# Expert dispatch of a one-core decoder kernel: 32 indirect scatters replaced by 32 indirect row gathers

### What does this kernel compute?

```python
T = B * S                                  # 1024 tokens, E = 32, K = 4, CAP = 128
flat = hidden_states.reshape(T, D)
scores = jax.nn.sigmoid(flat @ gate_w.T)
topk_idx, topk_w = route_tokens(scores, bias_corr)
e_flat = topk_idx.reshape(-1)
oh = jax.nn.one_hot(e_flat, E, dtype=jnp.int32)
pos = jnp.take_along_axis(jnp.cumsum(oh, axis=0) - 1, e_flat[:, None], axis=1)[:, 0]
tok = jnp.repeat(jnp.arange(T), K)
valid = pos < CAP
xe = jnp.zeros((E, CAP, D), flat.dtype).at[e_flat, pos].set(flat[tok], mode='drop')
h = relu2(jnp.einsum('ecd,ehd->ech', xe, up_w))
ye = jnp.einsum('ech,edh->ecd', h, down_w)
gathered = ye[e_flat, jnp.minimum(pos, CAP - 1)]
gathered = jnp.where(valid[:, None], gathered, 0.0) * topk_w.reshape(-1)[:, None]
routed = gathered.reshape(T, K, D).sum(axis=1).reshape(B, S, D)
shared = relu2(hidden_states @ shared_up_w.T) @ shared_down_w.T
return routed + shared
```

### Which lines change?

The token of each place is found on the chip, and the experts' tiles are gathered from a copy of the normed tokens in HBM. VectorE writes two one-hot factors in 16 bits for each token and choice: over the places (`c_at`) and over the experts, times the token's number (`c_tok`). TensorE sums their 32 products in one bank (`pe_c_invert`); an empty place gets token 0. GpSimd then gathers the 128 rows of each expert straight into the ring. The zero fill, the reloads and the bounds checks are gone. SP stores the normed tokens and the experts' results. On TensorE the shared expert's first down product comes ahead of the positions of half 1, and the two halves of the inverse stand around the first part of the second up product. Some semaphores are shared by more waits than before.

```diff
-            if s == BATCH + 2:
-                pool_c_scatter(g, range(HALF))
...
         def pe_c_pos(pe, half):
...
-                pe.wait_ge(T.qT, 2 * BATCH)
-            out = bank[5][:, 0:HALF * EXPERTS].rearrange("p (b e) -> p b e", b=HALF)
+                pe.wait_ge(T.pt, BLOCKS)
+            out = bank[2][:, 0:HALF * EXPERTS].rearrange("p (b e) -> p b e", b=HALF)
...
+        def pe_c_invert(pe, half):
+            if half == 0:
+                pe.wait_ge(T.pt, BLOCKS)
+            for n in range(HALF * TOPK * half, HALF * TOPK * (half + 1)):
+                if n % 4 == 0:
+                    pe.wait_ge(C.at, half + 1 + n + 4)
+                mm = pe.matmul(bank[3][:, 0:EXPERTS], c_at[:, n, :], c_tok[:, n, :],
+                               start=(n == 0), stop=(n == BATCH * TOPK - 1))
+            mm.then_inc(C.inv, 1)
...
         def pe_x_transpose(pe, e):
-            if e % 2 == 0:
-                pe.wait_ge(x_in[e // 2 % 4], 16 * (e // RING + 1))
+            pe.wait_ge(x_in[e % RING], 16 * (e // RING + 1))
...
         def dve_c_choose(v, half):
...
+            v.tensor_tensor(k4(c_tok[:, HALF * TOPK * half:HALF * TOPK * (half + 1), :]), k4(c_oh),
+                            tok_id[:, tiles].unsqueeze(2).unsqueeze(3).to_broadcast(full4), ALU.mult)\
+             .then_inc(C.at, 1)
...
         def dve_c_place(v, half):
...
-            done(v, v.tensor_scalar(bk(c_drop[:]), bk(c_p4[:]), float(CAP), SKIP, ALU.is_ge, ALU.mult),
-                 v.scalar_tensor_tensor(out=bk(c_row[:]), in0=bk(c_idxf[:]), scalar=float(CAP), in1=bk(c_p4[:]),
-                                        op0=ALU.mult, op1=ALU.add),
-                 v.tensor_scalar(bk(c_pc[:]), bk(c_p4[:]), float(CAP - 1), None, ALU.min))
-            v.tensor_tensor(bk(c_srow[:, tiles, :]), bk(c_row[:]), bk(c_drop[:]), ALU.add).then_inc(C.srow, 1)
+            for n in range(HALF * TOPK):
+                v.tensor_scalar(c_at[:, HALF * TOPK * half + n, :], iota_s[:, :], bk(c_p4[:])[:, n:n + 1], None,
+                                ALU.is_equal).then_inc(C.at, 1)
+            done(v, v.tensor_scalar(bk(c_pc[:]), bk(c_p4[:]), float(CAP - 1), None, ALU.min))
...
+        def dve_c_slots(v):
+            v.wait_ge(C.inv, 2)
+            v.tensor_copy(c_slot[:, :], bank[3][:, 0:EXPERTS]).then_inc(C.idx, 1)
...
-        def pool_c_scatter(g, tiles):
-            g.wait_ge(C.srow, tiles[-1] // HALF + 1)
-            if tiles[0] == 0:
-                g.wait_ge(C.zeroed, 16 * 4)
-            for b in tiles:
-                for k in range(TOPK):
-                    g.indirect_dma_start(xe_dram, bass.IndirectOffsetOnAxis(ap=c_srow[:, b, k:k + 1], axis=0),
-                                         h3[:, b, :], None, bounds_check=EXPERTS * CAP - 1, oob_is_err=False)\
-                     .then_inc(C.scat, 16)
+        def pool_x_gather(g):
+            g.wait_ge(C.idx, 1)
+            g.wait_ge(C.hst, 16 * BATCH)
+            for e in range(EXPERTS):
+                if e >= RING:
+                    g.wait_ge(C.xT, e - RING + 1)
+                g.indirect_dma_start(e_x[:, e % RING, :], None, h_dram,
+                                     bass.IndirectOffsetOnAxis(ap=c_slot[:, e:e + 1], axis=0))\
+                 .then_inc(x_in[e % RING], 16)
...
@block.sync
-            for i in range(4):
-                n = EXPERTS * CAP // 4
-                sp.dma_start(xe_dram[i * n:(i + 1) * n, :].rearrange("(p r) d -> p (r d)", p=P),
-                             zrow[:, :].unsqueeze(1).to_broadcast([P, n * D // P // 1024, 1024])
-                             ).then_inc(C.zeroed, 16)
...
+            def keep_h(tiles):
+                for b in tiles:
+                    sp.wait_ge(LN4.h, b + 1)
+                    sp.dma_start(h_dram[b * P:(b + 1) * P, :], h3[:, b, :]).then_inc(C.hst, 16)
...
+            load_experts(0)
+            sp.wait_ge(A.y, PAIRS)
+            load_experts(1)
+            keep_h(range(BATCH - 3))
+            sp.wait_ge(T.S, GROUPS * BATCH)
+            load_experts(2)
+            keep_h(range(BATCH - 3, BATCH))
+            sp.wait_ge(C.grow, 2)
+            load_experts(3)
             for q in range(EXPERTS // 2):
+                sp.wait_ge(C.ye, 2 * (q + 1))
                 at = 2 * q % RING
-                if q >= 4:
-                    sp.wait_ge(C.xT, 2 * (q - 3))
-                sp.dma_start(e_x[:, at:at + 2, :], xe_dram[2 * q * CAP:2 * (q + 1) * CAP, :]
-                             .rearrange("(i p) d -> p i d", p=P)).then_inc(x_in[q % 4], 16)
+                sp.dma_start(ye_dram[2 * q * CAP:2 * (q + 1) * CAP, :].rearrange("(i p) d -> p i d", p=P),
+                             e_y[:, at:at + 2, :]).then_inc(e_out[q % 4], 16)
...
@block.gpsimd
-            pool_c_scatter(g, range(HALF, BATCH))
-            for q in range(EXPERTS // 2):
-                g.wait_ge(C.ye, 2 * (q + 1))
-                at = 2 * q % RING
-                g.dma_start(ye_dram[2 * q * CAP:2 * (q + 1) * CAP, :].rearrange("(i p) d -> p i d", p=P),
-                            e_y[:, at:at + 2, :]).then_inc(e_out[q % 4], 16)
+            pool_x_gather(g)
...
@block.tensor
             pe_c_up(pe, 0)
+            pe_c_down(pe, range(HALF))
             pe_c_pos(pe, 1)
-            pe.wait_ge(C.placed, 2)
-            pe_c_down(pe, range(HALF))
-            pe_c_up(pe, 1)
+            pe_c_invert(pe, 0)
+            pe_c_up(pe, 1, range(SC // 2))
+            pe_c_invert(pe, 1)
+            pe_c_up(pe, 1, range(SC // 2, SC))
             pe_c_down(pe, range(HALF, BATCH))
             pe.wait_ge(C.rel, 2 * SC)
+            pe.wait_ge(C.idx, 1)
```

More of the change, by code:

```diff
@@ L45 @@
 NEG_BIG = -1e38
-SKIP = 8192.0
 ATT_SCALE = HD ** -0.5
@@ L93, in build @@
         lower_g = sb("lower_g", [P, EGROUPS, EGROUPS])
+        iota_s = sb("iota_s", [P, CAP])
+        tok_id = sb("tok_id", [P, BATCH])
         scratch = sb("scratch", [P, 36 * 256])
@@ L136, in build @@
         bank = [ctx.enter_context(nc.psum_tensor(f"bank{i}", [P, 512], F32)) for i in range(8)]
-        ld = sems("ld", "first x w0 w1 kv0 rows l1 moe")
-        cst = sems("cst", "ident small vones wfb")
+        ld = sems("ld", "first x w0 w1 kv0 rows l1")
+        cst = sems("cst", "ident vones")
         qs = sems("qw", "scale i b T row diag evacT evacrow")
@@ L197, in dve_quant @@
             v.tensor_scalar(z.q[:, b % 2, :], z.i[:, :], -ROUND, None, ALU.add).then_inc(z.sem.q, 1)
-        A = sems("a", "hT hTs F I V Q G U tf ti tv tg av b4 fix zero st z tz r gg u2 y res init4")
+        A = sems("a", "hT hTs F I V Q G U tf ti tv tg av b4 step st z tz r gg u2 y res")
         take = views(scratch)
@@ L299, in dve_a @@
                 v.scalar_tensor_tensor(out=a_b4[:, c, ::SEQ], in0=a_tf[:, c, ::SEQ], scalar=init4[:, c:c + 1],
[L300 to L303, removed]
+                                       in1=a_b4[:, c, ::SEQ], op0=ALU.mult, op1=ALU.add).then_inc(A.step, 1)
+            v.wait_ge(A.step, (KC + 1) * p + KC + 1)
+            v.memset(a_tf[:, :, ::SEQ], 0.0).then_inc(A.step, 1)
+            v.wait_ge(A.step, (KC + 1) * p + KC + 2)
             v.tensor_tensor_scan(a_st[:].rearrange("p c n -> p (c n)"), a_tf[:].rearrange("p c n -> p (c n)"),
@@ L647, in pool_b_step @@
                 norm(g, 2, s - 3, h3[:, s - 3, :])
-            if s == BATCH + 2:
-                pool_c_scatter(g, range(HALF))
-        C = sems("c", "hTp hT lg ex route placed sel pos srow grow zeroed scat sup_ rel sq sdn shy "
+        C = sems("c", "hTp hT lg ex route placed sel pos grow at inv idx hst sup_ rel sq sdn shy "
                       "xT xTs up hr h2 dn ye acc "
-                      "x0 x1 x2 x3 w0 w1 w2 w3 out0 out1 out2 out3 gat0 gat1")
+                      "x0 x1 x2 x3 x4 x5 x6 x7 w0 w1 w2 w3 out0 out1 out2 out3 gat0 gat1")
         h3 = views(h3_flat)([P, BATCH, D])
@@ L673, in build @@
         c_sel = sb("c_sel", BE, BF16)
-        c_w4, c_p4, c_ok, c_drop, c_row, c_pc = (
-            sb(f"c_{n}", [P, HALF, TOPK]) for n in ("w4", "p4", "ok", "drop", "row", "pc"))
+        c_w4, c_p4, c_ok, c_pc = (
+            sb(f"c_{n}", [P, HALF, TOPK]) for n in ("w4", "p4", "ok", "pc"))
+        c_tok = sb("c_tok", [P, BATCH * TOPK, EXPERTS], F16)
+        c_at = sb("c_at", [P, BATCH * TOPK, CAP], F16)
+        c_slot = sb("c_slot", [P, EXPERTS], U32)
         c_wv = sb("c_wv", [P, BATCH, TOPK])
         c_ws, c_wr = sb("c_ws", [P, HALF]), sb("c_wr", [P, HALF])
-        c_srow, c_grow = sb("c_srow", [P, BATCH, TOPK], U32), sb("c_grow", [P, BATCH, TOPK], U32)
+        c_grow = sb("c_grow", [P, BATCH, TOPK], U32)
         RING = 8
@@ L689, in build @@
         e_y = views(w0_flat)([P, RING, D])
-        x_in = (C.x0, C.x1, C.x2, C.x3)
+        x_in = (C.x0, C.x1, C.x2, C.x3, C.x4, C.x5, C.x6, C.x7)
         w_in = (C.w0, C.w1, C.w2, C.w3)
@@ L694, in build @@
         gat = (C.gat0, C.gat1)
-        zrow = sb("zrow", [P, 1024])
         take = views(w0_flat)
@@ L698, in build @@
```

(66 more changed lines are left out.)

### What does the profiler show before the change?

One profiled execution on the slowest core, in us unless ns is written; L12 is line 12 of the kernel. 1 busy time (PEld: TensorE's weight loads), 2 busy tenths in 40 slices (PEclk: granted clock), 3 DMA queues, 4 the chain that ended last, 5 costly groups with the idle time before them and its releaser, 6 DMA issues.

```text
span 489.8 us, 6551 instructions
## 1 busy us (share of the span) xinstructions
PE 365.2 (75%) x2029; PEld 284.0 (58%) x2029; DVE 298.1 (61%) x739; ACT 186.2 (38%) x531; POOL 218.3 (45%) x254
## 2 busy tenths in 40 slices
PE   2969996699999996578489923699977978970122
PEld 1858885477777775355379922477755757660010
DVE  3645435558888788870135525425657586678997
ACT  1122221265555573134045510346545536543300
POOL 2200003665766613577613346645646415128553
PEclk9989999799999997599879975959999589886555
DMA  7994003100000005114058622111111000000001
GB/s 262 340 410 155 1 0 119 54 0 2 1 1 2 2 0 173 43 57 143 4 177 241 200 93 64 43 44 43 45 45 32 12 0 1 2 11 0 12 21 43
DMA packets 20945, 35.51 MB, mean 72 GB/s; under 512 B 4447, under 2 KB 11994, under 8 KB 20784
## 3 DMA queue, kind: packets, MB, share of 16 engines
q1 hardware_dynamic: 16560, 25.81, 14.7%
q0 software_dynamic: 4352, 9.29, 6.5%
HBM read 24.75 MB, written 13.63 MB: 78 GB/s over the span
## 4 chain that ended last, share of the span: by engine, by line
PE 43%; DVE 25%; issue 11%; POOL 10%; ACT 4%; DMA 4%; SPq 2%; POOLq 0%; DVEq 0%; ACTq 0%
PE bank L370 8%; PE bank L391 7%; PE bank L235 7%; POOL xe_dram L962 4%; PE bank L379 3%; PE bank L793 3%; PE bank L803 3%; DVE t_nm L444 3%; POOL w L976 2%; PE bank L247 2%; DVE x_sb L951 2%; DVE scratch L1303 2%; PE bank L487 2%; PE bank L783 2%; DVE ln_st L158 1%
## 5 line engine op out<-in xcount | busy, mean ns | idle before, releaser
L417 ACT ACTIVATE t_pb<-bank,t_nm 128x128 f32<-128x128 f32 x256 | 73.4, 371 | 98.0 <-DVE t_nm L444 98.0
L166 POOL TENSOR_SCALAR ln_ve<-ln_mv 128x1 f32<-128x1 f32 x48 | 12.8, 267 | 149.6 <-DVE ln_mv L160 149.3
L370 PE MATMUL bank<-t_km,t_qT 128*128 128x512 f32 x128 | 76.5, 682 | 1.3 <-POOL t_km L453 1.3
L444 DVE TENSOR_REDUCE t_nm<-bank 128x4 f32<-128x512 f32 x64 | 43.8, 685 | 46.2 <-PE bank L370 46.0
L391 PEld LDWEIGHTS bank<-t_v,t_pt 128*128 128x128 f32 x512 | 65.8, 201 | 6.2 <-ACT t_pt L424 4.9
L391 PE MATMUL bank<-t_v,t_pt 128*128 128x17 f32 x512 | 65.7, 262 | 4.7 <-ACT t_pt L424 3.9
L453 POOL TENSOR_TENSOR t_km<-t_kf,head_rows 128x1024 f32<-128x1024 f32 x24 | 46.2, 1925 | 40.8 <-DVE t_kf L577 25.5
L235 PE MATMUL bank<-scratch,w 128*128 128x256 f32 x192 | 46.5, 406 | 6.9 <-ACT scratch L255 6.9
L235 PEld LDWEIGHTS bank<-scratch,w 128*128 128x128 f32 x192 | 39.3, 206 | 13.7 <-ACT scratch L255 5.1
L379 PE MATMUL bank<-ident,t_pb 128*128 128x128 f32 x256 | 41.5, 288 | 2.6 <-ACT t_pb L417 2.6
L424 ACT COPY t_pt<-bank 128x512 f32<-128x512 f32 x64 | 39.2, 613 | 0.2 <-PE bank L379 0.2
(11 more groups left out here) (214 smaller groups left out, 700.2 us busy)
## 6 DMA issues: line engine op xcount, KB each, us to landing
xe_dram<-zrow SPq DMA_DIRECT2D x4, 1024.0 KB, 11.5
scratch<-in_we SPq DMA_DIRECT2D x2, 2048.0 KB, 9.3
e_x<-xe_dram SPq DMA_DIRECT2D x16, 256.0 KB, 3.1
ye_dram<-w POOLq DMA_DIRECT2D x16, 256.0 KB, 3.0
e_w<-in_we SPq DMA_DIRECT2D x1, 2048.0 KB, 19.6
t_km<-in_we SPq DMA_DIRECT2D x1, 2048.0 KB, 9.1
w<-in_w SPq DMA_DIRECT2D x1, 1280.0 KB, 8.4
x_sb<-in_x SPq DMA_DIRECT2D x4, 256.0 KB, 5.3
```

The lines of the kernel that those rows point to most:

```text
L370: pe.matmul(bank4(n % 2), att.qT[:, b % 2, j // 2, :], att.km[:, b % 2, at:at + CH, :], start=True, stop=True).then_inc(T.S, 1)
L417: act.activation(att.pb[:, n % 2, i, :], bank4(n % 2)[:, i, :], ACT.Exp, bias=att.nm[:, b % 2, h:h + 1]).then_inc(T.P, 1)
L444: v.tensor_reduce(att.nm[:, b % 2, CH * j:CH * (j + 1)], bank4(n % 2), AX.X, ALU.max, negate=True).then_inc(T.nm, 1)
```

### What were the times without the change?

| | before |
|---|---|
| time, median of 3 runs | 495.74 us (492.1 to 496.2) |
| span of the profiled execution | 489.8 us (lower than the lowest of the timed runs; timed runs and spans are not mixed) |
| busy PE / DVE / ACT / POOL | 365.2 / 298.1 / 186.2 / 218.3 us |
| HBM read / written | 24.75 MB / 13.63 MB |
| chain of waits by engine | PE 43%, DVE 25%, issue 11%, POOL 10%, ACT 4%, DMA 4% |

### What did the forecast say?

The prediction took GpSimd's scatters to bound the kernel where the change acts. Its terms, 7 (earlier start) + 1 (warm TensorE) + 0.5 (stores on SP) - 1 (late gathers), took about 8 us off 495.74, giving 487.5 us, range 482 to 493.

### Faster or slower?

The kernel now needs 0.84% more time.

| | before | after |
|---|---|---|
| time, median | 495.55 us (491.83 to 496.24, 8 runs) | 498.46 us (496.44 to 503.44, 8 runs) |
| ratio, 95% interval | | 1.0084 (1.0047 to 1.0121) |
| span of the profiled execution | 489.8 us | 494.6 us |
| HBM read / written | 24.75 / 13.63 MB | 24.82 / 6.29 MB |
| DMA busy share and rate while the experts run | 0.67, 201 GB/s (247 to 283 us) | 0.83, 143 GB/s (239 to 290 us); up to 266 us 0.93, 124 GB/s |

The changed kernel is slower, by 0.8%. 487.5 us had been forecast.

A forecast was written before the change was run, and what follows sets the result against it.

The forecast's parts named there:

- the price of a gather: Experts' gathers: eight allowed ahead, landing in 2.81 us, the last just about when TensorE wants it; 1 us of loss allowed.
- change little: Result stores on SP instead of GpSimd: up to 1 us for the better, 0.5 in the sum.
- The other side: Gathers costing GpSimd about 1.9 us, or empty places' shared rows loading slowly: gathers end near 290, about 502 us; slower 0.06.
- scatters bounded the kernel: Before the experts: 32 GpSimd scatters of 0.99 us, each after about 0.3 us of issue, some 41 us in one row.
- TensorE's order would set the experts' start: Before the experts: TensorE's own order binds, not the gathers; experts begin near 240.3, 7 us earlier.
- the shared expert's first up product: VectorE's chain before the experts: plus 0.7 us for the product that writes the token factors of half 0.
- the new order: First down product on TensorE goes ahead of the placed positions: minus about 1.5 us of waiting for them.
- the position and inverse products: TensorE before the experts: plus about 3 us for position matmuls and 32 inverse matmuls, at 0.07 us.
- GpSimd issues a gather: Experts' gathers on GpSimd: 1.30 us each.
- TensorE comes to the experts warm: Start of the experts: TensorE arrives warm, worth about another 1 us.
- an expert takes 1.10 us: Experts on TensorE: 1.10 us each, from (282.54 - 247.34)/32.

### Why was the prediction wrong?

**The main cause.** The change made the kernel 0.8% slower because 3229 of the 4096 places are empty with these inputs, and the changed kernel fills every empty place with a gather of the same row of HBM. Reads of that one row held the DMA engines: between 239 and 266 us they were busy 0.93 of the time at 124 GB/s. Gathers landed in a median of 8.7 us, up to 14.3, and result stores in up to 20.6. With the empty places sent to 128 different rows, and every gather, store and queue kept, gathers landed in a median of 3.3 us, stores in 4.6 at most, and the kernel took 481.5 us, 0.9766 of the kernel before (0.9704 to 0.9827). So the cause is shown. With eight rows for the empty places it took 481.96 us, and with one row for each expert 492.3, each in a single run.

**The step that failed.** It was the price of a gather: that "with a lead of eight and a landing of 2.81 us, the last gather should land just about when TensorE wants it", with 1 us allowed for loss. The 2.81 us came from a gather of results in the kernel before, and was taken as the price of a gather of 128 rows of which most are the same. Here a gather cost the DMA engines 1.79 us one after the other, against 1.25 of issue on GpSimd and 1.10 of an expert on TensorE. With it failed the step that result stores "change little": they share the DMA engines with the gathers, and landed in up to 20.6 us.

The loss came in two stretches. From expert 8 (247.83) to expert 16 (261.22) the lead was used up, and TensorE waited for gathers: 13.4 us where eight experts need 8.8. From expert 16 to expert 21 (276.89) it took 15.7 us where 5.5 are needed, and there its waits ended with VectorE, which could not copy results out because the stores of earlier ones had not landed (waits of 3.60, 6.85 and 3.83 us). So 4.6 us were lost to late gathers and 10.2 to late stores. 1.2 us of these 14.8 were won back by the warm start told below: from the first transposes to the last up product the experts took 49.5 us (239.52 to 288.98), where the kernel before took 35.9 (247.34 to 283.26). 7.8 us won ahead of the experts, minus 13.5, plus 0.8 won behind them, is 4.9 lost at the first gather of results (294.38 against 289.46); the spans differ by 4.8.

**The other side was named, and held for unlikely.** The strongest way to a slower kernel had two branches: a gather costly on GpSimd, or that the rows which all empty places share load slowly. The second is what happened, and it cost less than the 502 us named for it, which had the gathers end near 290 us: the last one, without empty places, was issued at 280.04 and landed 3.1 us later. How many copies there are could have been counted from the reference in advance: of the 32 gathers 25 have 114 to 128 copies of row 0, one has 66, and six have none. That count would have been a reason to put the chance of a slower kernel above 0.06.

**What held.** That scatters bounded the kernel and that TensorE's order would set the experts' start: forecast near 240.3, measured 239.52. Here some luck helped, as the terms missed by up to 1 us each and partly cancelled: the shared expert's first up product on TensorE began 1.5 us later where 0.7 was allowed, the new order took 2.0 off where 1.5 was, and the position and inverse products with their waits added 2.1 where 3 was. GpSimd issues a gather in 0.95 plus 0.30 us, 1.25, where 1.30 was used. That TensorE comes to the experts warm, worth about 1 us: the granted clock is 1.00 (2.4 GHz) between 240 and 245 us, where the kernel before showed 0.50 (1.2 GHz) between 245 and 250, after TensorE had idled from 238 on. From the first transposes to those of expert 3 it needed 2.8 us (239.52 to 242.33) instead of 4.0 (247.34 to 251.38). In the stall the changed kernel loses the clock again, with 0.50 between 270 and 275, and the step from expert 19 to 20 there takes 2.1 us. That an expert takes 1.10 us held as well, though it was worked out with 282.54 as the end of the experts, where only the last but one's up product starts: the step between neighbours is 1.10 us in both kernels.

The busy times in stretches of 5 us, one of the kernel before and then three of the changed kernel, show both (columns: us, busy us and instructions of PE, PEld, DVE, ACT, POOL, then PEclk, DMA share, GB/s):

```profile
245.00:250.00 5.00, 2.63 (x11) 2.26 (x12) 0.00 (x0) 1.02 (x3) 0.00 (x0) 0.50 0.72 220
...
240.00:245.00 5.00, 4.70 (x35) 4.09 (x34) 2.47 (x8) 2.80 (x10) 3.77 (x4) 1.00 0.89 89
...
265.00:270.00 5.00, 0.83 (x7) 0.63 (x5) 0.00 (x0) 0.69 (x3) 1.44 (x2) 0.93 0.94 124
270.00:275.00 5.00, 3.63 (x13) 3.06 (x14) 1.16 (x4) 0.65 (x2) 0.95 (x1) 0.50 0.90 185
```

Between 265 and 270 us of the changed kernel TensorE, VectorE and ScalarE are nearly idle, GpSimd is busy for 1.44 us, and the DMA engines are busy throughout.

**What the plan is worth without the repeated row.** With the empty places on 128 different rows the span is 10.8 us shorter than that of the kernel before. The forecast's terms add up to 7.5 (7 for the earlier start, 1 for the warm TensorE, 0.5 for the stores on SP, less 1 for late gathers), which it rounded to 8. Measured with spread rows, by the timelines: the start 8.0 us earlier (239.36 against 247.34); the experts 0.9 shorter (35.0 against 35.9), which is the warm start's gain less some 0.3 in which they waited, as the only wait for a gather that the trace shows between 239 and 276 us is one of 0.5 us, of a weight load; 0.8 us less from the last up product to the first gather of results (5.4 against 6.2). That is 9.7; the remaining 1.1 lies behind that gather, and was not traced further.

**How the chain misleads.** In the changed kernel the longest piece of the chain is a store of results, 20.64 us, and TensorE did lose most of its time to such stores, so their move to SP looks guilty. With the stores left on SP and the empty places spread, the same stores land in a median of 2.7 us. The stores were held up by gathers from GpSimd's queue. The Trainium skill says in "DMA: Bandwidth & Descriptors", section "Issuing engines are not separate DMA queues", that DMAs of all issuing engines run on the same 16 DMA engines and interleave; the trace agrees, with stores of SP that took 5.3 us in the median and up to 20.6 beside slow gathers of GpSimd, and 2.7 and up to 4.6 beside quick ones.

**What stays open.** Where on the way from HBM to the DMA engines the reads of one row queue up is not shown. With one row for each expert the kernel took 492.3 us in its one run, so that gave back part: copies within a gather cost, and the same row in the gathers around it costs more. A finer measure of the two was not taken: the copies in a gather were not varied between 16 and 128, and that rows 32 KB apart, as in that run, are in each other's way was not ruled out. Inputs that fill the experts evenly weren't tried.

### What carries over to other kernels?

Give the padding of an indirect gather different rows; eight were enough here, and fewer were not tried. A default index of 0 is the easiest to write and costs 15.6 us here (spans of 494.6 against 479.0 us). Before pricing a gather, count from the data how often an index repeats: a duration from another gather holds only for its own indices. When DMA engines are busy to the full at a low rate, ask which transfer holds them, and don't blame the queue whose transfer is the longest piece of the chain.

### What did the runs show of the hardware that was not expected?

Gathers that mostly read the same 1 KB row ran at 128 KB in 1.79 us, an estimated 73 GB/s (128 x 1,024 bytes over 1.79 us; one of the fifteen gathers timed had no empty place, and stores took their share of the DMA engines beside them). The same gathers, with the empty places on eight neighbouring rows, landed in a median of 3.1 us instead of 8.7.
